# First batch: where the down weights are requested, the squares summed and the next x normalised

## The diff under test

In the first batch the down weights (`down_hi`) are requested behind the four accumulating requests of the routed rests and not ahead of them. ScalarE squares the second half of the channels before it waits for `down_hi` and negates it. The sums of squares are taken apart: the first pair is added before the first coefficients, the second pair and the total after both mixes of the first tile and the splits of the gated states. TensorE sums them across partitions after unit (1, 1) instead of after unit (1, 0), into the bank `wide[1]` in every batch, and no longer waits for the mean square before the first mix transpose; the mean square is taken between the two mixes of the second tile. The next x is normalised after the second tile's activations.

```diff
@@ -142,6 +142,8 @@
 
         rec_ps = [proj[:, 0:H]] * (NT - 1) + [gate_ps[0][:, 0:H]]
         ffn_ps = [proj[:, H:2 * H]] * (NT - 1) + [up_ps[0][:, 0:H]]
+
+        sums_ps = wide[1]
 
         HALF = T // 2
         HT = NT // 2
@@ -320,13 +322,13 @@
             for w in range(2 * NU):
                 rou_round(w)
             half_rstd(1)
-            nc.gpsimd.dma_start(down_hi[:], down_w).then_inc(downhi_loaded, 16)
             for w in range(2):
                 pool.wait_ge(rouneg_ready, w + 1)
                 rou_rest(w)
             for w in range(2, 2 * NU):
                 pool.wait_ge(rouneg2_ready, w - 1)
                 rou_rest(w)
+            nc.gpsimd.dma_start(down_hi[:], down_w).then_inc(downhi_loaded, 16)
             pool.wait_ge(table_stored, 16)
             for b in range(NB):
                 pick(b, 0)
@@ -458,15 +460,14 @@
                         shared_act(0, d)
                     square(0, 0)
                     unit_act(0, 0, 0)
+                    square(0, 1)
                     sc.wait_ge(downhi_loaded, 16)
                     nc.scalar.activation(down_lo[:], down_hi[:].bitcast(fp32), ACT.Copy, scale=-1.0).then_inc(downneg_ready, 1)
-                    square(0, 1)
                     unit_act(0, 0, 1)
                     for d in range(DC):
                         gated_high(0, d)
                     for d in range(DC):
                         shared_high(0, d)
-                    normalise(1)
                 else:
                     for d in range(DC):
                         for j in range(d * HT, (d + 1) * HT):
@@ -491,6 +492,8 @@
                 unit_act(b, 1, 0)
                 take_mixedT(b, 0)
                 unit_act(b, 1, 1)
+                if b == 0:
+                    normalise(1)
                 unit_act(b, 2, 0)
                 take_mixedT(b, 1)
                 if b < LAST:
@@ -583,10 +586,11 @@
                 nc.vector.scalar_tensor_tensor(gated[:, d], gs[:, d], gnorm_sb[:, d:d + 1], state[:, d], ALU.mult,
                                                ALU.mult).then_inc(gated_ready, 1)
 
+            def pair_squares(b, d):
+                dve.wait_ge(state2_ready, (b * DC + d + 1) * SQ)
+                nc.vector.tensor_tensor((pair0, pair1)[d], state2[:, 2 * d], state2[:, 2 * d + 1], ALU.add).then_inc(pair_ready, 1)
+
             def sum_squares(b):
-                for d in range(DC):
-                    dve.wait_ge(state2_ready, (b * DC + d + 1) * SQ)
-                    nc.vector.tensor_tensor((pair0, pair1)[d], state2[:, 2 * d], state2[:, 2 * d + 1], ALU.add).then_inc(pair_ready, 1)
                 wait_apart(dve, pair_ready, b * DC + DC)
                 nc.vector.tensor_tensor(sumsq, pair0, pair1, ALU.add).then_inc(sumsq_ready, 1)
 
@@ -650,7 +654,7 @@
             def mean_square(b):
                 dve.wait_ge(sumsqps_ready, b + 1)
                 nc.vector.tensor_scalar(meansq[:].rearrange("p (h t) -> p t h", h=2),
-                                        aux[:, 0:NT].rearrange("p (t h) -> p t h", h=2), 0.25 / H, RMS_EPS, ALU.mult,
+                                        sums_ps[:, 0:NT].rearrange("p (t h) -> p t h", h=2), 0.25 / H, RMS_EPS, ALU.mult,
                                         ALU.add).then_inc(meansq_ready, 1)
 
             def mixed_low(b, j):
@@ -730,6 +734,7 @@
                     shared_mul(0, 1)
                     tile_stats(1, slice(HT, NT))
                     moments(1, slice(0, NT))
+                    pair_squares(0, 0)
                     coefs(0, 0)
                 else:
                     for d in range(DC):
@@ -748,26 +753,31 @@
                     gated_low(b, 0)
                     gated_low(b, 1)
                     shared_mul(b, 1)
+                    for d in range(DC):
+                        pair_squares(b, d)
                     sum_squares(b)
                     coefs(b, 0)
                     if b < LAST:
                         normal_offset(b + 1)
                 mix(b, 0, 0)
-                if b == 0:
+                mix(b, 0, 1)
+                if b == 0:
+                    for d in range(DC):
+                        gated_low(0, d)
+                    pair_squares(0, 1)
                     sum_squares(0)
-                mix(b, 0, 1)
-                mean_square(b)
-                if b == 0:
-                    for d in range(DC):
-                        gated_low(0, d)
                     normal_offset(1)
+                else:
+                    mean_square(b)
                 for d in range(DC):
                     shared_low(b, d)
                 if b == 0:
                     mixed_low(0, 0)
                 coefs(b, 1)
                 mix(b, 1, 0)
-                if b > 0:
+                if b == 0:
+                    mean_square(0)
+                else:
                     mixed_low(b, 0)
                 mix(b, 1, 1)
                 residual(b, 0)
@@ -899,7 +909,7 @@
                 pe.wait_ge(logits_ready, b + 1)
                 pe.wait_ge(sumsq_ready, b + 1)
                 for j in range(HT):
-                    last = nc.tensor.matmul(aux[:, 2 * j:2 * j + 2], sumsq[:, j * P:(j + 1) * P], sides[:], start=True,
+                    last = nc.tensor.matmul(sums_ps[:, 2 * j:2 * j + 2], sumsq[:, j * P:(j + 1) * P], sides[:], start=True,
                                             stop=True)
                 last.then_inc(sumsqps_ready, 1)
 
@@ -1000,10 +1010,10 @@
                 unit(b, 1, 0)
                 if b == 0:
                     pe.wait_ge(sha_ready, 1)
-                    square_sums(0)
-                pe.wait_ge(meansq_ready, b + 1)
                 mix_transpose(b, 0)
                 unit(b, 1, 1)
+                if b == 0:
+                    square_sums(0)
                 pe.wait_ge(sha_ready, b * DC + 2)
                 project_channels(b, 0)
                 project_mixed(b, 0)
```

More of the change, by code:

```diff
@@ L755, in _ @@
                 mix(b, 0, 0)
-                if b == 0:
-                    sum_squares(0)
                 mix(b, 0, 1)
-                mean_square(b)
                 if b == 0:
@@ L762, in _ @@
                         gated_low(0, d)
+                    pair_squares(0, 1)
+                    sum_squares(0)
                     normal_offset(1)
+                else:
+                    mean_square(b)
                 for d in range(DC):
```

## The computation

```python
xn = layernorm(x)
# recurrence
i, f, g = xn @ Wi.T, xn @ Wf.T, xn @ Wg.T
gate = sigmoid(f);  v = silu(i) * (1 - gate)
o[t] = gate[t] * o[t-1] + v[t]
rms = o * rsqrt(mean(o * o, axis=-1) + 1e-5)
rec = (rms * gnorm_w * g * sigmoid(g)) @ Wo.T
# routed part: 4 of 128 experts, each a mix of 8 basis blocks of 128
probs = softmax(xn @ w_router);  p, idx = top_k(probs, 4);  w = p / (sum(p) + 1e-8)
basis = silu(xn @ w_gate) * (xn @ w_up)               # 8 blocks of 128
mix = amp2 / (sum(amp2) + 1e-8)                       # amp2: squared amplitudes, summed in pairs
ffn = sum_e w_e * scale[idx_e] * (sum_k mix[idx_e, k] * basis_k) @ w_down
# shared part
shared = (silu(xn @ sg) * (xn @ su)) @ sd
out = x + rec + ffn + shared
```

## The kernel as it stood

| | |
|---|---|
| time, median of 3 runs | 204.21 us (204.12 to 204.33) |
| the profiled execution's own time | 203.63 us |
| its span in the trace | 201.8 us |
| TensorE matmul busy | 195.4 us (97%) |
| VectorE busy | 161.3 us (80%) |
| ScalarE busy | 103.6 us (51%) |
| GpSimd busy | 87.7 us (43%) |
| granted TensorE clock | 1.00 over the span |

### Its profile

One profiled execution on the slowest core, in us unless ns is written; L12 is line 12 of the kernel. 1 busy time (PEld: TensorE's weight loads), 2 busy tenths in 40 slices (PEclk: granted clock), 3 DMA queues, 4 the chain that ended last, 5 costly groups with the idle time before them and its releaser, 6 DMA issues.

```text
span 201.8 us, 3157 instructions
## 1 busy us (share of the span) xinstructions
PE 195.4 (97%) x1056; PEld 166.2 (82%) x1056; DVE 161.3 (80%) x452; ACT 103.6 (51%) x211; POOL 87.7 (43%) x94
## 2 busy tenths in 40 slices
PE   6999998999999999999999999999999999999994
PEld 6799877778898888888898888888899888888883
DVE  2899979699687897978777988897688478897774
ACT  2487996633239698126119699314417787121120
POOL 1816879870005888800003788730001787740000
PEclk9999999999999999999999999999999999999999
DMA  4999945300004000000005000000001000000001
GB/s 122 381 409 276 208 72 79 56 7 27 26 28 134 2 2 3 3 26 5 26 0 162 2 3 2 3 4 26 26 3 55 4 2 2 3 2 29 5 22 52
DMA packets 9232, 11.62 MB, mean 58 GB/s; under 512 B 3200, under 2 KB 7424, under 8 KB 9216
## 3 DMA queue, kind: packets, MB, share of 16 engines
q0 software_dynamic: 3488, 5.77, 13.6%
q1 hardware_dynamic: 5152, 5.51, 8.1%
q10 hardware_dynamic: 576, 0.14, 0.3%
HBM read 9.32 MB, written 2.10 MB: 57 GB/s over the span
## 4 chain that ended last, share of the span: by engine, by line
PE 78%; DVE 8%; DMA 6%; POOL 3%; issue 2%; ACT 2%; DVEq 0%; ACTq 0%; POOLq 0%
PE gate_ps L890 19%; PE up_ps L890 18%; PE wide L809 12%; PE proj L816 9%; PE up_ps L809 4%; PE gate_ps L809 4%; DVE mixed L647 3%; DMA mix_table<-mixw 3%; PE wide L832 3%; POOL picked L310 2%; PE up_ps L816 2%; DMA picked<-mix_table,rank 2%; DVE basis L632 2%; DMA x_sb<-x 2%; PE wide L824 1%
## 5 line engine op out<-in xcount | busy, mean ns | idle before, releaser
L310 POOL DMA_INDIRECT picked<-mix_table,rank x64 | 69.0, 1078 | 81.1 <-DVE rank L561 61.6
L424 ACT ACTIVATE act<-gate_ps 128x512 f32<-128x512 f32 x32 | 19.1, 597 | 61.4 <-PE gate_ps L890 61.3
L647 DVE SCALAR_TENSOR_TENSOR mixed<-basis,coef,mixed 128x128 f32<-128x128 f32 x112 | 39.5, 353 | 4.0
L632 DVE TENSOR_TENSOR basis<-act,up_ps 128x512 f32<-128x512 f32 x32 | 21.9, 685 | 13.3 <-ACT act L424 13.3
L890 PE MATMUL gate_ps<-rou_hi,xT_hi 128*128 128x512 f32 x64 | 26.7, 417 | 0.7 <-DVE basis L632 0.4
L890 PE MATMUL gate_ps<-rou_hi,xT_lo 128*128 128x512 f32 x64 | 25.4, 396 | 0.0
L890 PE MATMUL up_ps<-rou_hi,xT_hi 128*128 128x512 f32 x64 | 25.3, 395 | 0.0
L890 PE MATMUL up_ps<-rou_hi,xT_lo 128*128 128x512 f32 x64 | 25.3, 395 | 0.0
L890 PE MATMUL up_ps<-rou_lo,xT_hi 128*128 128x512 f32 x64 | 25.2, 393 | 0.0
L890 PE MATMUL gate_ps<-rou_lo,xT_hi 128*128 128x512 f32 x64 | 25.2, 393 | 0.0
L890 PEld LDWEIGHTS gate_ps<-rou_hi,xT_hi 128*128 128x128 f32 x64 | 12.0, 188 | 3.9 <-issue 1.3
(11 more groups left out here) (209 smaller groups left out, 466.8 us busy)
## 6 DMA issues: line engine op xcount, KB each, us to landing
rou_hi<-routed_w POOLq DMA_DIRECT2D x4, 512.0 KB, 7.4
rou_lo<-routed_w POOLq DMA_DIRECT2D x4, 512.0 KB, 8.7
out<-out_sb SPq DMA_DIRECT2D x16, 128.0 KB, 1.7
x_sb<-x SPq DMA_DIRECT2D x3, 512.0 KB, 3.8
picked<-mix_table,rank POOLq DMA_INDIRECT x64, 2.3
rec_st<-rec_w SPq DMA_DIRECT2D x3, 256.0 KB, 5.6
down_hi<-down_w POOLq DMA_DIRECT2D x1, 640.0 KB, 9.6
down_lo<-down_w POOLq DMA_DIRECT2D x1, 640.0 KB, 6.3
```

The costliest lines, as they stand in the source:

```text
L310: nc.gpsimd.indirect_dma_start(picked[:, j, e], None, table, bass.IndirectOffsetOnAxis(rank8[:, j, e:e + 1], 0)).then_inc(picked_loaded[j] ...
L424: nc.scalar.activation(act[u][:], gate_ps[u][:], ACT.Silu).then_inc(act_ready[u], 1)
L632: nc.vector.tensor_tensor(basis[u][:], act[u][:], up_ps[u][:], ALU.mult).then_inc(basis_ready[u], 1)
L647: nc.vector.scalar_tensor_tensor(m[:], basis[u][:, k * P:(k + 1) * P], c, m[:], ALU.mult, ALU.add).then_inc(mix_steps, 1)
```

## Measured

The edit saved 0.64% of the run time.

| | before | after |
|---|---|---|
| time, median of 6 runs | 204.44 us (204.12 to 205.08) | 203.26 us (202.89 to 203.51) |
| the profiled execution's own time | 203.63 us | 203.32 us |
| its span in the trace | 201.8 us | 201.5 us |

The ratio is 0.9936, 95% interval 0.9915 to 0.9957 (the two medians divide to 0.9942): the change takes 1.2 us (0.6%) off. In a later series the whole change took 202.86 us where the kernel before took 204.65, ratio 0.9923 (0.9893 to 0.9954). The two traces differ by much less than the medians, 0.3 us. One execution of a kernel is not its median. Of 54 runs of the kernel before two (206.60 and 206.83 us) count as slow and stay out of the ratios; the others lay between 203.49 and 206.52 us, and only two of them were quicker than the traced one, 203.63 us.

The account below looks back on a forecast made before the run. TensorE runs gapless from 44 to about 194 us, so VectorE's chain to the second tile's mix transpose (43.78 us) bounds; -0.8 + 0.8 - 1.58 and about 0.2 gives -1.4, taken as -1.3 us: 202.9 us, range 202.3 to 203.9.

Parts of the forecast that it names:

- VectorE's wait of 1.58 us for the copy of the transposed mix goes: On VectorE after the splits: with the next x normalised later, ScalarE copies the transposed mix early, saving 1.58 us.
- the first tile's second mix starts near 31.7 us, 0.8 us sooner: On VectorE: with the sums of squares moved from between tile 0's mixes, the second starts near 31.7, not 32.49 us.
- the way to be slower: Picked rows, queued behind down_hi, land later by its 640 KB; 3 us would give 205.9 us; chance of slower 0.08.
- the rests land sooner: In the full transfer queue: moving the down weights' request lets the routed rests land sooner, with down_hi near 28 us.
- The sum of -1.4 us at the second tile's transpose: At TensorE's second-tile mix transpose, 43.78 us before: -0.8 + 0.8 - 1.58 and about 0.2 us gives -1.4 us.
- the sums behind it: On VectorE: the sums of squares left after one pair sum come back behind the second mix, costing about 0.8 us.
- the mean square took 0.1 us: On VectorE: the mean square, now inside the second tile, was forecast to cost about 0.2 us together with the semaphores.
- the down weights' rest might be late for the projection: At TensorE's projection: the down weights' rest, 6.3 us from issue, would land near 37.4 us, just when wanted; a little loss.

## Looking back

### Why the prediction was right, and where its sum was not

The main cause of the outcome, 203.26 us instead of 204.44 us, is the later normalisation of the next x. Moved alone it brought the kernel to 203.19 us against 204.53 us, ratio 0.992 (0.9882 to 0.9959). With the sums and their bank changed but the normalisation left where it was, the ratio was 0.998 (0.9948 to 1.0016), and with only the request of the down weights moved 1.0015 (0.9986 to 1.0045).

**The forecast: 202.9 us, 1.3 us faster, range 202.3 to 203.9.** Measured: 203.26 us, 1.18 us faster, and 1.79 us faster in a later series. Direction and size held, the size in part by luck, as the sum below shows.

**That VectorE's wait of 1.58 us for the copy of the transposed mix goes: right.** ScalarE works in the order of its program. Before, it stood 2.25 us for the next x's offset and then normalised for 2.08 us from 36.12 us, so the copy, whose transpose was done at 35.19 us, came at 38.58 us. VectorE's wait is 1.58 to 1.59 us in each of the three traces in which the normalisation stood first (the kernel before, the down weights alone moved, the sums alone moved), and absent in the five in which it stands behind the second tile's activations. This fits that the sums alone gained nothing that shows: they went from ahead of the second mix to behind it and still stand ahead of the next x's offset. Counted from the first use of the picked rows, the offset came after 6.98 us with the sums moved (29.98 to 36.96 us) and after 7.12 us before (28.80 to 35.92 us), so the normalisation and the copy behind it came hardly sooner.

**That the first tile's second mix starts near 31.7 us, 0.8 us sooner: wrong.** It started at 32.99 us, 0.5 us later than before. The step that failed is that the sum let the picked rows land at 28.77 us as before; their delay behind `down_hi`, which shares their queue, was named only as the way to be slower. `down_hi` landed at 29.7 us and not near 28, and the picked rows at 30.53 us. Not all of these 1.76 us is the late request's: with the request alone put back they were used at 29.99 us, 0.56 us sooner than in the whole change. The trace of the kernel before had them earlier than the three other traces with the early request, where they were used at 29.67 to 29.99 us against 28.80. In the new trace the transfers also fell from about 400 GB/s to between 58 and 164 GB/s for some 2.6 us. The early traffic was 640 KB shorter by then, and the rests were requested only from 14.35 us on, which fits; that this idle time made the picked rows late isn't shown by itself.

**That the rests land sooner: borne out by most traces, but not by the pair before and after.** With the early request TensorE waited for them 0.28 us (the kernel before), 1.09 (the normalisation alone moved), 1.29 (the whole change with the early request) and 1.58 us (the sums alone moved). With the late one it waited 0.35 us in two traces and not at all in the two of the later series, which has no trace with the early request beside it. The late request so trades about 1 us at the rests for 0.6 to 1.8 us at the picked rows. Put back alone, the kernel took 202.69 us, 0.6 and 0.2 us under the whole change; moved alone, 0.7 us over the kernel before, ratio 1.0015 (0.9986 to 1.0045). Both medians point to a small cost of the late request, and neither shows it.

**The sum of -1.4 us at the second tile's transpose: wrong for the traces it was made for.** From trace to trace that transpose moved only from 43.78 to 43.52 us, 0.26 us, and TensorE's waits fell from 1.70 to 1.28 us. Term by term on VectorE: the second mix came 0.5 us later (forecast 0.8 sooner), the sums behind it took 0.9 us (forecast 0.8), the wait of 1.58 us went as forecast, the mean square took 0.1 us (forecast 0.2 with the semaphores), and small shifts took off another 0.2 us. So the term of the second mix, off by 1.3 us, is the one that made the sum wrong. The forecast read its rows from one traced execution (203.63 us) and took its gain off the median (204.21 us). The three other kernels with the early request waited 0.8 to 1.3 us more for the rests than that trace did, and used the picked rows 0.9 to 1.2 us later. If the usual execution of the kernel before is like them, the two errors, a cost left out and a trace that was too good, cancel. That last point is argued from those kernels' traces, as the kernel before was traced once; it fits that with the sums alone moved, a kernel whose median (204.31 us) is near that of the kernel before, the traced execution took 204.74 us and the transpose came at 44.89 us.

**What the moved sums add once the normalisation is late: open.** With both, and the down weights requested early, the kernel took 202.69 us, ratio 0.9913 (0.9880 to 0.9946); with the normalisation alone moved 203.19 us, ratio 0.9920. These can't be told apart.

**That the down weights' rest might be late for the projection: it wasn't in the whole change.** It landed at 37.8 us (31.57 plus 6.2), and TensorE reached the projection at 38.71 us with no wait. With `down_hi` requested behind the first gathers TensorE waited 0.21 us for it.

Over all eight traces the span less TensorE's waits between 7 and 46 us is 199.7 to 200.3 us, while these waits go from 1.28 to 3.45 us. So a moment saved on another engine counted only where it took away one of these waits: with the down weights behind the gathers the picked rows came 1.9 us sooner, and the kernel took 203.12 us against 202.86 us of the whole change beside it.

The Trainium skill, DMA: Bandwidth & Descriptors, section Queues, rings and completion order, says, where it describes the queues of SyncE and ScalarE, that on each SDMA engine descriptors are consumed in ring order. The traces agree for GpSimd's queue: the four small gathers, the last requested at 25.18 and 25.16 us in two traces of one chip, landed at 30.26 us behind the down weights and by 28.35 us ahead of them.

### What to carry to other kernels

Before a stage is called bound by one chain, look for an in-order engine that does work for the next batch ahead of a small copy which the current one needs: moving 2.08 us of such work behind the copy paid 1.3 us here and brought TensorE no new wait up to 194 us. Count what that work itself waits for, too: 2.25 us stood in front of it, with the copy behind. When a large transfer moves in a queue shared with small ones, sum up the waits of everything behind it, on both sides; here a request moved by nine microseconds shifted waits of 0.6 to 1.8 us from one place to another and changed the total by nothing that these runs could tell from none. And compare the traced execution's own time with the median before a sum is taken from its rows: here a trace 0.8 us under the median had waits for transfers that were shorter than in its sister kernels by about the size of the effect.

### What the runs showed of the hardware

In the kernel after, the plain copy of 640 KB moved at 364 to 434 GB/s once the transfers requested before it in GpSimd's queue were done. The accumulating copies ahead of it ran at some 210 GB/s, and so did that of the down weights' own 640 KB later on (205 and 209 GB/s at 34.5 to 36.8 us), which took 6.2 us from issue to landing.

The landing follows the burst by a while: that of the down weights had all but ended near 28.5 us, and their completion came at 29.7 us.
